# End of a cross attention: sums on TensorE, a folded output projection, and the residual added ahead of a branch

## What was changed

- The last two tiles' `probs` are no longer added to `den` by VectorE; TensorE sums them with the ones straight from `probs`. The first pass's sums are made ahead of the last values.
- The reciprocals are taken from PSUM, pass by pass, and the first pass's part of the output is normalised as soon as its sums are there.
- `bd_v` is multiplied into `wo` on the chip (`vo`, copied from PSUM by ScalarE), so that one product follows the normalised output, in two halves.
- The range test works on the reciprocals (their largest and smallest), behind the normalisation, and the uniformity test moves behind it too. The last three mask activations follow the last exponentials.
- The bias is added to the residual in a buffer of its own, and the projection is added ahead of the branch; the general path repeats the end for itself.

```diff
+    vo = mem.sb("vo", [P, CT, D])
...
-    spare = three[:, 1, 1:3].rearrange("p j g q -> p (j g) q")
+    spare = three[:, 0, 0:2].rearrange("p j g q -> p (j g) q")
+    vo_ps = [three[:, 0, 2]] + [three[:, 1, n] for n in range(HG - 1)]
+    proj = [one[:].rearrange("p g q -> p (g q)"), three[:, 0, 2].rearrange("p g q -> p (g q)")]
+    ok_ps = three[0:1, 1, 0, 0, 0:1]
+    with_bias = xn
...
-                        if (u == 0) if isinstance(i, int) and i == LAST else (r == u):
+                        if (u == tiles_of(i)[-1]) if isinstance(i, int) and i == LAST else (r == u):
...
             per_turn(body, act)
+            for t in range(CT):
+                act.wait_ge(S["vo"], t + 1)
+                act.activation(vo[:, t], vo_ps[t].rearrange("p g q -> p (g q)"), ACT.Copy).then_inc(S["voE"], 1)
...
+            tail(dve.reciprocal(tmp[:], dsum[:].rearrange("p n b q -> p (n b) q")))
+            tail(dve.tensor_tensor(tok[:], raw[:].rearrange("p n b q -> p (n b) q"), tmp[:], ALU.mult))
+            dve.wait_ge(S["proj"], 2 * QT)
+            for m in range(QT):
+                tail(dve.tensor_tensor(xres[:, m], with_bias[:, m], proj[m], ALU.add))
...
-                    if u % 2 == 0:
-                        if isinstance(i, int) and i == LAST:
-                            uniform()
+                    if u % 2 == 0 and not (isinstance(i, int) and i == LAST):
                         add(i, u, run)
 
             per_turn(body, dve)
 
 
-            dve.wait_ge(S["den_sum"], 1)
-            dve.wait_ge(S["pv"], PASSES * NT)
-            count(dve.tensor_copy(dsum[:].rearrange("p n b q -> p (n b) q"), spare))
-            count(dve.tensor_copy(raw[:, 1], acc[:]))
-            flat = dsum[:].rearrange("p n b q -> p (n b) q")
-            count(dve.tensor_scalar(tmp[:], flat, DEN_MIN, None, ALU.is_ge))
-            count(dve.scalar_tensor_tensor(tmp[:], flat, DEN_MAX, tmp[:], ALU.is_le, ALU.mult))
-            count(dve.tensor_reduce(sums[:, 1:2], tmp[:], AXY, ALU.min))
-            count(dve.tensor_scalar(sums[:, 2:3], sums[:, 1:2], 1.0, None, ALU.is_lt))
-            count(dve.tensor_tensor(sums[:, 3:4], sums[:, 0:1], sums[:, 2:3], ALU.add))
+            assert len(tiles_of(LAST)) == 2
+            tail = Chain(dve, S["norm"])
+            for n in range(PASSES):
+                part = slice(GP * n, GP * (n + 1))
+                dve.wait_ge(S["den_sum"], n + 1)
+                tail(dve.reciprocal(tmp[:, part], spare[:, part]))
+                if n == PASSES - 1:
+                    dve.wait_ge(S["pv"], PASSES * NT)
+                tail(dve.tensor_tensor(tok[:, part], acc[:] if n == PASSES - 1 else raw[:, n], tmp[:, part], ALU.mult))
+            uniform()
+            for n, op in enumerate((ALU.max, ALU.min)):
+                count(dve.tensor_reduce(sums[:, 1 + n:2 + n], tmp[:], AXY, op))
+            count(dve.tensor_scalar(sums[:, 1:2], sums[:, 1:2], 1.0 / DEN_MIN, None, ALU.is_le))
+            count(dve.scalar_tensor_tensor(sums[:, 1:2], sums[:, 2:3], 1.0 / DEN_MAX, sums[:, 1:2], ALU.is_ge, ALU.mult))
+            count(dve.scalar_tensor_tensor(sums[:, 3:4], sums[:, 1:2], 1.0, sums[:, 0:1], ALU.is_lt, ALU.add))
             dve.wait_ge(S["oksum"], 1)
-            dve.tensor_scalar(flag[:], three[0:1, 0, 0, 0, 0:1], 0.5, None, ALU.is_gt).then_inc(S["flag"], 1)
-            dve.wait_ge(S["flag"], 1)
+            dve.tensor_scalar(flag[:], ok_ps, 0.5, None, ALU.is_gt).then_inc(S["flag"], 1)
+            dve.wait_ge(S["wo_in"], 48)
+            for m in range(QT):
+                count(dve.tensor_tensor(with_bias[:, m], xres[:, m], bo[:], ALU.add))
+            dve.wait_ge(S["proj"], QT)
+            for m in range(QT):
+                count(dve.tensor_tensor(xres[:, m], with_bias[:, m], proj[m], ALU.add))
             general = dve.value_load(flag[0:1, 0:1], min_val=0, max_val=1)
             with dve.If(general):
-                general_vector(dve)
+                general_vector(dve, tail)
             with dve.Else():
                 dve.nop()
-            tail = Chain(dve, S["norm"])
-            tail(dve.reciprocal(tmp[:], flat))
-            tail(dve.tensor_tensor(tok[:], raw[:].rearrange("p n b q -> p (n b) q"), tmp[:], ALU.mult))
-            dve.wait_ge(S["vp"], 1)
-            dve.tensor_copy(tok2[:], three[:, 0, 1:3].rearrange("p b g q -> p (b g) q")).then_inc(S["vpE"], 1)
-            dve.wait_ge(S["wo_in"], 48)
-            dve.wait_ge(S["proj"], 1)
-            for m in range(QT):
-                tail(dve.tensor_tensor(xres[:, m, :], xres[:, m, :], bo[:], ALU.add))
-                tail(dve.tensor_tensor(xres[:, m, :], xres[:, m, :],
-                                       three[:, 1].rearrange("p j g q -> p j (g q)")[:, m], ALU.add))
...
-            left = len(tiles_of(LAST))
-            for u in range(left - LAG, left):
-                values_of(LAST, u)
-
-            pe.wait_ge(S["den"], PASSES * NT // 2)
-            for n in range(PASSES):
+            first_left = PASSES * NT - len(tiles_of(LAST))
+
+            def den_sums(n, parts, first):
+
                 for g in range(GP):
-                    for k in range(2):
+                    for part in parts:
                         for j in range(HG):
-                            last = pe.matmul(spare[HD * j:HD * (j + 1), GP * n + g], ones[:, 0:HD], den[:, n, k, j, g],
-                                             start=g == 0 and k == 0, stop=True, skip_group_check=True,
-                                             tile_position=(0, HD * j))
-            last.then_inc(S["den_sum"], 1)
-            pe.wait_ge(S["okrow"], 12)
-            pe.matmul(three[0:1, 0, 0, 0, 0:1], sums[:, 3:4], ones[:, 0:1], start=True, stop=True).then_inc(S["oksum"], 1)
+                            last = pe.matmul(spare[HD * j:HD * (j + 1), GP * n + g], ones[:, 0:HD], part[:, j, g],
+                                             start=first and g == 0 and part is parts[0], stop=True,
+                                             skip_group_check=True, tile_position=(0, HD * j))
+                return last
+
+            def value_out(t):
+
+                pe.matmul(vo_ps[t].rearrange("p g q -> p (g q)"), bd_v[:], wo[:, t], start=True, stop=True)\
+                  .then_inc(S["vo"], 1)
+
+            def project(parts, signal):
+
+                for m in range(QT):
+                    for t in parts:
+                        last = pe.matmul(proj[m], tok[:, t, m * P:(m + 1) * P], vo[:, t], start=t == 0,
+                                         stop=t == CT - 1, skip_group_check=True)
+                    if t == CT - 1:
+                        last.then_inc(signal, 1)
+
+            pe.wait_ge(S["exp"], 2 * first_left + 2)
+            pe.wait_ge(S["den"], PASSES * NT // 2 - 1)
+            den_sums(0, [den[:, 0, 0], den[:, 0, 1]], True).then_inc(S["den_sum"], 1)
+            pe.wait_ge(S["wo_in"], 48)
+            value_out(0)
+            values_of(LAST, 0)
+            den_sums(1, [den[:, 1, 0], den[:, 1, 1], probs[:, 0]], True)
+            pe.wait_ge(S["exp"], 2 * PASSES * NT)
+            den_sums(1, [probs[:, 1]], False).then_inc(S["den_sum"], 1)
+            values_of(LAST, 1)
+            for t in range(1, CT):
+                value_out(t)
+            pe.wait_ge(S["norm"], 2)
+            pe.wait_ge(S["voE"], CT)
+            project(range(GP), S["proj"])
+            pe.wait_ge(S["norm"], 2 * PASSES)
+            project(range(GP, CT), S["proj"])
+            pe.wait_ge(S["okrow"], 10)
+            pe.matmul(ok_ps, sums[:, 3:4], ones[:, 0:1], start=True, stop=True).then_inc(S["oksum"], 1)
...
+                pe.wait_ge(S["norm"], 2 * PASSES + 2)
+                project(range(CT), S["proj"])
+                pe.wait_ge(S["proj"], 2 * QT)
             with pe.Else():
                 pe.nop()
-
-            pe.wait_ge(S["norm"], 2)
-            pe.wait_ge(S["wo_in"], 48)
-            for t in range(CT):
-                last = pe.matmul(three[:, 0, 1 + t // GP, t % GP], bd_v[:], tok[:, t], start=True, stop=True)
-            last.then_inc(S["vp"], 1)
-            pe.wait_ge(S["vpE"], 1)
-            for m in range(QT):
-                for t in range(CT):
-                    last = pe.matmul(three[:, 1].rearrange("p j g q -> p j (g q)")[:, m], tok2[:, t, m * P:(m + 1) * P], wo[:, t],
-                                     start=t == 0, stop=t == CT - 1)
-            last.then_inc(S["proj"], 1)
...
-        "bd_wv_t": blocks(given["L0_xattn_Wv"].T),
+        "bd_wv": blocks(given["L0_xattn_Wv"]),
```

More of the change, by code:

```diff
@@ L166, in cross_attention @@
     tok = mem.sb("x_tok", [P, CT, SQ])
-    tok2 = mem.sb("x_tok2", [P, CT, SQ])
     qt = mem.sb("qt", [P, CT, SQ])
@@ L203, in cross_attention @@
         "qE_act", "qE_dve", "probe_sc", "peak", "shift", "hide", "bias", "mask_in", "shown", "score", "exp", "pv",
-        "den", "den_zero", "raw", "den_sum", "okrow", "oksum", "flag", "norm", "vp", "vpE", "proj",
```

(7 more changed lines are left out.)

## The computation

```python
def _L0_xattn_ref(values, keys, query, mask, Wv, Wk, Wq, Wo, bo):   # 16 heads of 32
    v = jnp.einsum('nlhd,ed->nlhe', values.reshape(N, Lk, HEADS, HEAD_DIM), Wv)
    k = jnp.einsum('nlhd,ed->nlhe', keys.reshape(N, Lk, HEADS, HEAD_DIM), Wk)
    q = jnp.einsum('nqhd,ed->nqhe', query.reshape(N, Lq, HEADS, HEAD_DIM), Wq)
    energy = jnp.einsum('nqhd,nkhd->nhqk', q, k) / np.sqrt(HEAD_DIM)
    attn = jax.nn.softmax(jnp.where(mask == 0, -1e+20, energy), axis=-1)
    out = jnp.einsum('nhql,nlhd->nqhd', attn, v).reshape(N, Lq, EMBED)
    return out @ Wo.T + bo

x = x + _L0_xattn_ref(ctx_1024, ctx_1024, _layernorm(x), mask, Wv, Wk, Wq, Wo, bo)
x = x + _L0_attn_ref(_layernorm(x), past_states, ...)
x = x + _L0_ffn_ref(_layernorm(x), ...)
```

## Baseline

| | before |
|---|---|
| median of 3 runs | 1466.82 us (1465.28 to 1470.36) |
| the profiled execution's own time | 1464.73 us |
| its span | 1462.8 us |
| mean granted TensorE clock | 0.97 |
| TensorE matmul busy | 1310.2 us (90%) |
| VectorE busy | 1070.1 us (73%) |
| ScalarE busy | 1019.3 us (70%) |

### Profiler output for the unedited kernel

One profiled execution on the slowest core, in us unless ns is written; L12 is line 12 of the kernel. 1 busy time (PEld: TensorE's weight loads), 2 busy tenths in 40 slices (PEclk: granted clock), 3 DMA queues, 4 the chain that ended last, 5 costly groups with the idle time before them and its releaser, 6 DMA issues. The chain is left out here.

```text
span 1462.8 us, 39104 instructions
## 1 busy us (share of the span) xinstructions
PE 1310.2 (90%) x15512; PEld 693.5 (47%) x15512; DVE 1070.1 (73%) x510; ACT 1019.3 (70%) x1444; POOL 22.9 (2%) x20
## 2 busy tenths in 40 slices
PE   4999999999998899999999999499999986599996
PEld 3555555555554455555555554254464552344443
DVE  3999999999999899999999999523523674411101
ACT  2999999999999899999999999011202770132221
POOL 2000000000000000000000000001100000000000
PEclk8999999999999999999999999799999998699998
DMA  6444444444444444445444443040003001989960
GB/s 242 148 147 137 156 151 147 137 153 153 142 143 148 118 152 147 136 154 153 141 144 150 151 140 115 2 166 29 30 0 113 4 2 63 346 333 396 396 253 16
DMA packets 101234, 214.06 MB, mean 146 GB/s; under 512 B 9646, under 2 KB 10158, under 8 KB 101180
## 3 DMA queue, kind: packets, MB, share of 16 engines
q1 hardware_dynamic: 101180, 213.32, 43.8%
HBM read 212.76 MB, written 0.52 MB: 146 GB/s over the span
## 5 line engine op out<-in xcount | busy, mean ns | idle before, releaser
L452 DVE TENSOR_TENSOR rk<-rk,probs 128x4096 f32<-128x4096 f32 x196 | 867.4, 4426 | 22.1 <-ACT probs L339 15.1
L339 ACT ACTIVATE probs<-sc_three,bias 128x1536 f32<-128x1536 f32 x392 | 606.6, 1547 | 0.0
L524 PE MATMUL sc_one<-qt,kt 32*128 32x256 f32 x1572 | 446.9, 403 | 51.2 <-ACT probs L337 47.1
L524 PE MATMUL sc_three<-qt,kt 32*128 32x256 f32 x4716 | 452.4, 403 | 0.0
L554 PE MATMUL acc<-probs,nat 128*32 128x256 f32 x6272 | 421.5, 386 | 7.9 <-DVE raw L469 6.3
L524 PEld LDWEIGHTS sc_one<-qt,kt 32*128 32x128 f32 x1572 | 262.8, 185 | 236.7 <-ACT probs L337 215.2
L524 PEld LDWEIGHTS sc_three<-qt,kt 32*128 32x128 f32 x4716 | 278.5, 185 | 0.0
L337 ACT ACTIVATE probs<-sc_one,bias 128x512 f32<-128x512 f32 x392 | 271.8, 693 | 8.9 <-PE sc_three L524 8.7
L554 PEld LDWEIGHTS acc<-probs,nat 128*32 128x32 f32 x6272 | 164.2, 109 | 206.8 <-issue 130.7
L805 ACT ACTIVATE rk<-b_bank,brk_c 128x512 f32<-128x512 f32 x16 | 11.0, 685 | 111.7 <-PE b_bank L1047 111.7
L348 ACT ACTIVATE x_junk<-msk 128x256 f32<-128x256 int32 x198 | 84.3, 426 | 0.0
(11 more groups left out here) (249 smaller groups left out, 886.4 us busy)
## 6 DMA issues: line engine op xcount, KB each, us to landing
kt<-in_ctx_k SPq DMA_DIRECT2D x196, 256.0 KB, 2.7
nat<-in_ctx_v SPq DMA_DIRECT2D x196, 256.0 KB, 3.0
w<-in_w SPq DMA_DIRECT2D x16, 2048.0 KB, 17.9
msk<-in_mask_c SPq DMA_DIRECT2D x66, 384.0 KB, 3.0
rk<-in_w SPq DMA_DIRECT2D x8, 2048.0 KB, 15.9
wr<-in_w SPq DMA_DIRECT2D x4, 2048.0 KB, 12.5
past<-in_w SPq DMA_DIRECT2D x4, 2048.0 KB, 16.6
past<-in_past_t SPq DMA_DIRECT2D x1, 2048.0 KB, 17.3
```

What stands on the lines that cost most here:

```text
L339: act.activation(probs[:, u % SLOTS, 1:HG], three[:, u % 2], ACT.Exp, bias=bias[:, 1, at]).then_inc(S["exp"], 1)
L452: dve.tensor_tensor(into, into, probs[:, u % SLOTS:u % SLOTS + 2], ALU.add).then_inc(S["den"], 1)
L524: return pe.matmul(out, keys[rows], qt[rows, of], start=True, stop=True, tile_position=(HD * j, 0))
```

## Timing with the edit

Faster: a run takes 1.1% less time than it did.

| | before | after |
|---|---|---|
| median, us | 1467.60 of 4 runs | 1450.93 of 4 runs (1447.47 to 1452.20) |
| ratio to before | | 0.9892 (95% interval 0.9873 to 0.9912) |
| span of the profiled execution, us | 1462.8 | 1450.1 |
| loop's last add to the self attention's start, us | 42.8 | 25.9 |
| first eight matmuls of the self attention, us | 3.5 | 6.2 |

The kernel is 16.7 us faster by the medians and 15.9 us (12.9 to 18.6) by the ratio. The fourth row runs from the end of VectorE's last add in the loop to the first matmul of the self attention, the fifth from there to the start of the next eight matmuls.

The account below looks back on a forecast made before the run. The alternating VectorE and TensorE chain from the loop's last add to the self attention was taken as the bound: 19.4 us off, 2 given back, 17.4 net, so 1466.8 becomes about 1449.5 us, range 1445.5 to 1454.5.

Parts of the forecast that it names:

- nearly all of it reaches the end: Between the loop's last add and the self attention: later work starts behind this stretch, so nearly all saved there shortens the kernel.
- both terms: Ahead of the self attention: 19.4 us taken off the chain, and 2 us given back to TensorE's clock.
- The chain's sum: From the loop's last add at 913.26 us, new steps summed forward to the self attention's start at 936.6.
- sums, leftover values and one folded product are about 7.0 us: TensorE behind the loop's last add: at full clock these take about 7.0 us, so second sums at 920.3.
- the way to lose: TensorE's 2.5 us wait drops the clock to 0.50 through the self attention's opening: gain gone, about 1468 us; slower 0.02.
- The rest of the sum: Behind the second sums: reciprocal about 3.28 us, multiply 0.7, projection 6.9, then flag, four adds of 0.7, branch and stage change.
- What is given back: TensorE idles nearly 5 us ahead of the self attention, its clock may fall: 2 us taken off the gain.
- What comes off the path: Before the self attention: an add of about 4.45 us, copies, uniformity test, most range test, flag wait, first product of 3.78.

## Looking back

### Why the prediction was right, and where its sum was not

The main cause of the 16.7 us (1467.60 to 1450.93; 15.9 by the ratio) is that the one chain of work between the loop's last add and the self attention became 16.9 us shorter, 42.8 to 25.9 us, and most of that lies in the normalisation. With the old normalisation alone put back (copies, range test, flag, then one reciprocal of 6.55 us) this chain was 36.2 us, 10.3 longer, 1.8 of them the clock, and the kernel took 1458.57 us. With the new normalisation alone in the kernel before, the normalised output came 9 us earlier and the chain was 7.2 us shorter, but only about 5 us were left in the time, 1462.00, since TensorE's clock then fell ahead of its products and of the self attention. What the rest of the 16.9 us comes from was not taken apart: the moved uniformity test, the first pass's sums made ahead and the bias added ahead were not tried alone.

**That nearly all of it reaches the end** held, as far as the runs can tell. From profile to profile the self attention starts 16.55 us earlier, and the span is 12.7 shorter. Of the 3.9 us between them, 2.7 are its slow opening. In the experts' stage, whose code is the same, the time from its first load to the end was 215.3 us before and 218.4 after; over the eight kernels profiled it was 212.7 to 218.4. So a single pair of profiles is not good to 3 us, and the ratio of the runs, 0.9892, is the figure to trust.

**That the time came within 1.4 us** of the forecast of 1449.5 is in part luck. The forecast took 19.4 us off the chain and gave 2 back, 17.4 net. In the profiles the chain and the opening behind it are together 14.2 us shorter (46.3 to 32.1), so both terms missed in the same direction, by 3.2 us in all. The medians show 16.7 nonetheless; the 14.2 lies within the ratio's 12.9 to 18.6, and where the difference comes from is not shown.

**The chain's sum** was too short by 2.5 us: 23.3 forecast (913.26 to 936.6), 25.9 measured. The step that failed is "sums, leftover values and one folded product are about 7.0 us": they took 9.4, from the add's end at 913.6 to the second reciprocal's start at 923.0. The forecast took full clock there, and named the fall of the clock in TensorE's 2.5 us wait for the add only as the way to lose. It did fall: the 32 matmuls of the first sums took 3.21 us at a granted clock of 0.58, and 1.91 when the first sums no longer waited for the add (chain 21.7 us, of the 4.2 us gained 2.6 the wait itself; kernel 1447.31). It recovered by 918.3, so the whole gain was not lost. With extra matmuls behind the flag's product, and the same code ahead of it, the clock stayed at 1.00 here and the step took 7.7 us: of the 2.3 us, about 1.6 are the clock, and the rest is a sum that was too short at full clock. The Trainium skill, TensorE: Matmul & The Clock Gate, section "Part 1: The HAM clock gate", says that the number of slow matmuls varies from run to run of one kernel. The traces agree in kind: behind this wait of 2.4 to 2.6 us, each kernel profiled once, the clock fell in three of the five kernels that have it and stayed at 1.00 in two.

**The rest of the sum** held: 3.36 and 0.69 us for reciprocal and multiply (3.28 and 0.7 forecast), 7.0 for the projection (6.9), and 1.98 for branch and change of stage against 1.67. The forecast had the folded products copied just when the second pass is normalised, and so it was, at 927.1 us. But only the copies hold the projection up: its first half does not need the second pass, and its second half starts at 930.78.

**What is given back** was put at 2 us and is 2.7: the first eight matmuls of the self attention took 6.2 us instead of 3.5, at 0.54, behind 5.00 us of idle time. With TensorE fed ahead of it they took 4.3, although the DMA engines were busier beside them (0.68 of the first 6 us, not 0.43); so it is the clock and not the loads.

**What comes off the path** was wrong in two items. The forecast counted the last add, 4.45 us, and the first product with its copy, 5 us, as taken off. With the add put back on VectorE the kernel took 1447.33 us and its chain 22.6: nothing was lost. The add is done at 917.7 us, and TensorE, busy with first sums, a folded product and values until 918.0, reaches the second sums only then. Summing two more tiles costs TensorE 1.7 us, and these lie on the path, since the folded products behind them are what the projection waits for. With the two products put back the chain grew by 2.4 us, 1.6 of them clock. So taking the add off gained nothing and the fold under 1 us. The forecast's time did not suffer from it, since its sum was worked out forward from the new order and not from the list of what was removed.

### What to carry to other kernels

Work the new chain out forward, engine by engine, and do not add up what was removed: an add or a product that leaves the path is worth only the time by which its engine was last, and it costs its full time where the engine that takes it over is last. Where one engine's chain alternates with another's, look first for tests and wide slow operations that stand between two needed results (here a range test, a flag and a 6.55 us reciprocal) and split or postpone them. Then mark every gap in which TensorE idles and price it twice, with the clock kept and with the clock fallen; a wait for more than the next operation needs, as that of the first sums for the last add, is a cheap one to remove (here 4.2 us of the chain, for one changed wait).

### What the runs showed of the hardware

- The same idle time does not always cost the same. Behind 2.4 to 2.6 us TensorE's clock fell in three kernels of five. Behind 3.50 us it stayed at 1.00 in the kernel before, and behind 3.52 us it fell with the reciprocals alone. Behind 4.9 to 5.3 us it fell in all six gaps seen. Nor need it fall within the gap: behind the changed kernel's 2.58 us it was still 1.00 when TensorE began again at 913.77 us, 0.84 on average until 914.5 and 0.50 from there to 917.5.
- A branch can hold TensorE longer than its wait. In the kernel with extra matmuls in the branch the flag was written at 932.5 us, and the first matmul behind the branch started at 937.0. In this gap the DMA engines moved two packets, both of instructions, for which engine the view does not say:

```profile
q8 instruction: 1, 0.02, 1.4%
q14 instruction: 1, 0.01, 0.7%
```

The Trainium skill, Runtime: NRT & Kernel Launch, section "Instruction fetch mechanics", says that a taken branch whose target is not yet at hand must wait for its instructions to be fetched. The trace agrees as far as it goes: instructions were fetched in this gap of 4.5 us, and in the kernel before none were between 931.2 and 933.0 us, where VectorE went on 1.15 us behind the flag, nor between 952.6 and 956.0, ahead of the self attention. How much of the gap is the fetch was not tried.
